# Two steps of an attention loop at a time: score, score, maxima, maxima, values, values

### Which function is being tuned?

```python
x = L0_attn_x                                   # (2, 1024, 256) f32
xn = _layernorm(x, axis=-1)
# attention: 32 query heads, 8 key/value heads, D = 8
Q = _apply_rope((xn @ Wq.T).reshape(b, s, H, D), cos, sin)
K = _apply_rope((xn @ Wk.T).reshape(b, s, KVH, D), cos, sin)
V = (xn @ Wv.T).reshape(b, s, KVH, D)
K, V = jnp.repeat(K, 4, axis=2), jnp.repeat(V, 4, axis=2)
scores = jnp.einsum('bqhd,bkhd->bhqk', Q, K) / math.sqrt(D)
probs = jax.nn.softmax(scores, axis=-1)
out = jnp.einsum('bhqk,bkhd->bqhd', probs, V).reshape(b, s, H * D) @ Wo.T
# ffn: a shared expert and 8 routed ones, top 2 of a router
shared = jax.nn.silu(xf @ shared_gate) * (xf @ shared_up) @ shared_down
gated = jax.nn.silu(jnp.einsum('nd,edf->enf', xf, w_gate))
up = jnp.einsum('nd,edf->enf', xf, w_up)
y = jnp.einsum('enf,efd->end', gated * up, w_down)
x = x + out + shared + jnp.einsum('ne,end->nd', combine, y)
```

### What does the change do?

Each pass of the loop that makes JOBS now lists two steps: both score jobs, the turn if one falls in the pair, both maxima jobs, both values jobs. The jobs and their number are the same; all engines follow the new order, and so does the assignment of banks.

```diff
-    for i in range(STEPS + LAG):
-        if i < STEPS:
-            jobs.append(("score", i))
-        if i % KT == TURN_AT and i // KT + 1 < KV:
-            jobs.append(("turn", i // KT + 1))
-        if LEAD + i < MAXIMA:
-            jobs.append(("max", LEAD + i))
-        if i >= LAG:
-            jobs.append(("values", i - LAG))
+    for first in range(0, STEPS + LAG, 2):
+        both = (first, first + 1)
+        jobs += [("score", i) for i in both if i < STEPS]
+        jobs += [("turn", i // KT + 1) for i in both if i % KT == TURN_AT and i // KT + 1 < KV]
+        jobs += [("max", LEAD + i) for i in both if LEAD + i < MAXIMA]
+        jobs += [("values", i - LAG) for i in both if i >= LAG]
     return jobs + [("out", t) for t in range(OT)]
```

### Where does the old version spend its time?

The page is one execution under the profiler, slowest core; times in us unless marked ns, Lnnn a source line. Parts: engine busy times, 40 slices in busy tenths (PEclk is TensorE's granted clock), DMA queues, the critical chain, the costliest instruction groups (busy, mean ns, idle before and its releaser), DMA issues.

```text
span 162.1 us, 2836 instructions; the slowest of 8 cores (160.6 to 162.1 us)
## 1 busy us (share of the span) xinstructions
PE 147.1 (91%) x1090; PEld 69.9 (43%) x1090; DVE 121.7 (75%) x168; ACT 98.2 (61%) x154; POOL 64.4 (40%) x83
## 2 busy tenths in 40 slices
PE   6729899575999799999999999999999999999993
PEld 2217789563778233323323233332333322322992
DVE  1897699899689997877878778788778775360652
ACT  3117555440344877886976976877886887898000
POOL 8950372898103999707506605704702002000000
PEclk9975899876599999999999999999999999999999
DMA  4999443530049976000010000002000000011001
GB/s 135 220 310 328 165 157 97 165 73 0 4 135 231 143 171 264 4 32 0 0 35 1 0 32 4 0 32 65 4 30 2 0 9 30 0 36 49 32 20 67
DMA packets 10974, 12.50 MB, mean 77 GB/s; under 512 B 1216, under 2 KB 8912, under 8 KB 10704
## 3 DMA queue, kind: packets, MB, share of 16 engines
q1 hardware_dynamic: 10960, 12.31, 27.2%
HBM read 9.41 MB, written 2.89 MB: 76 GB/s over the span
## 4 chain that ended last, share of the span: by engine, by line
PE 76%; DVE 13%; ACT 4%; issue 2%; DMA 2%; ACTq 0%
PE psum L897 22%; PE psum L869 21%; PE psum L847 17%; PE psum L881 5%; PE psum L920 5%; PE psum L790 2%; DVE xn L610 2%; DMA res<-x 2%; DVE rope_b L647 1%; ACT xnT L469 1%; PE psum L858 1%; PE psum L780 1%; DVE rank L670 1%; PE psum L815 1%; PE psum L904 1%
## 5 line engine op out<-in xcount | busy, mean ns | idle before, releaser
L714 DVE TENSOR_REDUCE unit_max<-psum 128x2 f32<-128x1024 f32 (+1 forms) x73 | 78.1, 1090 | 17.4 <-PE psum L847 16.7
L545 ACT ACTIVATE probs<-psum 128x1024 f32<-128x1024 f32 (+1 forms) x75 | 66.2, 899 | 19.3 <-PE psum L869 17.0
L847 PE MATMUL psum<-k_stack,q_stack 128*128 128x512 bf16 x128 | 38.9, 391 | 2.9 <-DVE gu L683 2.8
L897 PE MATMUL psum<-probs,v_aug 128*32 128x256 f32 x512 | 40.7, 391 | 0.2 <-ACT probs L545 0.2
L869 PE MATMUL psum<-q_stack,k_stack 128*128 128x512 bf16 x128 | 39.1, 384 | 1.0 <-ACT gu L528 0.6
L397 POOL CAST neg_parts<-neg_max 128x8 bf16<-128x8 f32 x8 | 1.8, 219 | 56.3 <-DVE neg_max L721 56.2
L897 PEld LDWEIGHTS psum<-probs,v_aug 128*32 128x32 f32 x512 | 10.2, 108 | 26.1 <-issue 20.4
L847 PEld LDWEIGHTS psum<-k_stack,q_stack 128*128 128x128 bf16 x128 | 12.1, 99 | 17.4 <-DVE gu L683 3.5
L869 PEld LDWEIGHTS psum<-q_stack,k_stack 128*128 128x128 bf16 x128 | 7.5, 97 | 27.4 <-issue 21.8
L881 PE MATMUL psum<-x_high,w_gu_high 128*128 128x256 f32 x40 | 13.6, 341 | 1.8 <-POOL w_gu_low L386 1.8
L386 POOL TENSOR_TENSOR w_gu_low<-gu,w_gu_high 128x512 fp32r<-128x512 f32 x10 | 13.2, 1354 | 4.6 <-DVE w_gu_high L619 4.6
(11 more groups left out here) (93 smaller groups left out, 147.2 us busy)
## 6 DMA issues: line engine op xcount, KB each, us to landing
gu<-wgu SPq DMA_DIRECT2D x10, 256.0 KB, 8.3
w_dn<-wdn SPq DMA_DIRECT2D x1, 1280.0 KB, 7.6
res<-x SPq DMA_DIRECT2D x4, 256.0 KB, 4.7
xn<-weights_by_expert SPq DMA_DIRECT2D x1, 1024.0 KB, 6.8
heads_out<-heads SPq DMA_DIRECT2D x8, 128.0 KB, 1.7
q_stack<-q_stacks SPq DMA_DIRECT2D x8, 96.0 KB, 6.3
k_stack<-k_stacks SPq DMA_DIRECT2D x16, 48.0 KB, 6.2
q_stacks<-parts SPq DMA_DIRECT2D x1, 384.0 KB, 4.3
```

What stands on the lines that cost most here:

```text
L545: act.activation(probs[:, i % PSLOTS, part * BLK:(part + n) * BLK], psum[:, bank:bank + n, :].rearrange("p b n -> p (b n)"), ACT.Exp, scal ...
L714: nc.vector.tensor_reduce(unit_max[:, g % 2, a * OT + qt, part:part + n, kh], psum[:, bank:bank + n, :], AX.X, ALU.max).then_inc(max_done, 1)
L847: last = nc.tensor.matmul(pb((PLACE["max", m] + t) % RING), q_stack[:, g, t, a, qt * P:(qt + 1) * P], k_stack[:, g, kh * BLK:(kh + 1) * BL ...
L897: last = nc.tensor.matmul(pb(COLLECT)[h * VW:(h + 1) * VW, 0:OWN], v_aug[:, g, kt, :], probs[:, i % PSLOTS, t * BLK + a * OWN:t * BLK + (a ...
```

### How long did it take before?

| | us |
|---|---|
| median of 2 runs (lowest, highest) | 163.96 (163.76, 164.17) |
| profiled execution; span of its slowest core | 164.02; 162.1 |
| TensorE busy over the span | 147.1 (91%) |
| VectorE, ScalarE, GpSimd busy | 121.7, 98.2, 64.4 |
| 104 to 120 us: TensorE, VectorE, ScalarE busy, of 16.00 | 16.00, 12.93, 12.49 |
| from the first values job that starts at 64.55 to the one eight steps on, at 77.08 | 12.53 |
| share of the chain that ended last: values, score, maxima matmuls | 22%, 21%, 17% |

### What was expected?

TensorE was taken to bound the loop. Six turned pairs lose about 3.9 us, groups add some tenths, ordinary pairs gain next to nothing, the tail nothing: 163.96 + about 3.7 gives 167.6 us, range 165.2 to 169.4.

### What happened to the run time?

Slower: a run takes 1.1% more time than it did.

The changed kernel takes 165.56 us in the median (165.03 to 166.00, 11 runs), the kernel before 163.80 us (163.24 to 164.27, 10 runs). The ratio is 1.011, with a 95% interval of 1.009 to 1.013: about 1.8 us longer, which is clear of the noise but stays within the 2% that would make it slower by the metric. The profiled execution took 165.09 us, with a span of 163.2 us on its slowest core.

The account below looks back on a forecast made before the run.

Parts of the forecast that it names:

- the two waits: In the loop: TensorE waits for a bank held by the pair's first exponential, and for row copies following both exponentials.
- An ordinary pair gains next to nothing: Pairs of steps without a turn: the wait for the first score job's bank makes them about 3.05 us, against 3.08 before.
- A turned pair loses 0.6 to 0.7 us: Six pairs with a turn: next score job not before about 3.9 us, against 3.3 before; about 3.9 us lost in all.
- Some tenths more a group, for split exponentials and the reduction that closes a group: In each group of maxima: the closing reduction and the split exponentials add some tenths of a us.
- The tail without maxima is bound by its exponentials and gives nothing: End of the loop, steps without maxima jobs: exponentials bound it, so the doubled order saves nothing there.

### Why was the prediction right or wrong?

The prediction said 167.6 us, 3.6 us longer than before. Measured were 165.56 us, 1.8 us longer. The direction and the two waits were right. Two terms of its sum failed: the loss of the six pairs of steps with a turn, put at 3.9 us and measured at 2.5, and the end of the loop, put at nothing and measured at 0.93 us saved.

**The main cause.** Doubling saves TensorE about 0.24 us per two steps. Before, it took 3.08 us for them without a gap. Two values jobs in a row take 1.00 us instead of 2 x 0.57, and there is one change from maxima to values, 0.53 us, instead of two. Two waits take back more than that. The four jobs of an ordinary pair (two score, two maxima) need eight banks and the ring has seven, so the last maxima matmul needs a bank of the pair's own first score job, and waits for its exponential: the pair takes 3.04 us and not 2.84. In each of the six turned pairs the next score job waits until ScalarE has done two exponentials and the row copies one after the other: 3.70 to 3.75 us, against 3.30 before. With the first exponential in two instructions and its first bank released early, the kernel took 162.07 us; with the copies shared between ScalarE and VectorE, 162.81 us; with both, 159.57 us, 4.2 us faster than the kernel before. So the saving was real, and these two waits turned it into a loss. Against the kernel before, the six turned pairs cost 2.5 us, the first pairs of the loop 0.4, and the pair with the last turn, whose rows VectorE copies, 0.3; the ordinary pairs gave back 0.4 and the steps without maxima 1.2. That makes the 1.6 to 1.7 us by which the loop is longer.

**An ordinary pair gains next to nothing (forecast about 3.05 us).** Right: 3.04 to 3.05 us, and 3.11 where the first exponential was split. The reason given, the bank of the first score job, was the one shown: with that bank released early such a pair took 2.84 us, in a few cases 2.90.

**A turned pair loses 0.6 to 0.7 us.** Right in kind, too large in size: it lost 0.40 to 0.45. This is the largest step that failed. The prediction added the times of single instructions, 0.64 us to the first exponential, 2 x 1.02 and 1.18 for the copies, to 3.86, and called it about 3.9. In a row they overlap: two exponentials took 1.94 us instead of 2.04 (2.00 where one was split), and the copies began 0.12 us before the second one had ended. With 0.05 us up to the next score job that gives the measured 3.70 and 3.75. The Trainium skill, "ScalarE: Activation LUTs", in its section "What ACT_TABLE_LOAD costs", says that ACTIVATEs in a row overlap by about 93 ns; the trace's 0.10 us agrees. Six pairs were put at 3.9 us and lost 2.5: 1.4 us of the error, about 0.8 of it the overlap and the rest rounding up, since 3.86 against 3.30 is 3.4 us for six. The sum has a flaw of its own: 3.9 and some tenths a group can make 3.7 only if the twenty ordinary pairs give back 0.03 us each, a term that it does not name.

**Some tenths more a group, for split exponentials and the reduction that closes a group.** Nearly absent: the pairs with that reduction took 3.04 or 3.05 us as well. In one of them VectorE needed 2.42 us for the reductions of the two maxima jobs and 0.17 for the closing one, and was still idle for 0.42 us after it. Only three ordinary pairs in five groups, those whose first exponential was split, took 3.11 us.

**The tail without maxima is bound by its exponentials and gives nothing.** Wrong: it was 0.93 us shorter (8.61 instead of 9.54 from step 56 to the last values job). Before, TensorE bound it, without a gap, at 1.11 us a step, where a single exponential takes 1.02; even at that price the term was not nothing. The doubled values brought TensorE to 1.97 us a pair, and ScalarE kept up, with its last eight exponentials in 7.91 us without a gap. Only the last values job waited for its exponential, 0.23 us (0.17 before).

**What was left out.** The prediction put the late start of the next group down to the place of the row copies in ScalarE's order. That was half of it. A pair with a turn takes nine of the ring's places and the ring has seven banks, so the next score job also needs the banks of the pair's second score job. With the copies moved back between the exponentials the kernel took 167.06 us, 1.5 us longer: the wait went over to the exponential, and the pair took 3.94 to 4.00 us. The first eight steps lost 0.8 us, double a later group's 0.36. In their second pair a score matmul waited 0.31 us for an exponential and a maxima matmul 0.31 us for a reduction. That the first pair has no values jobs behind it is a likely reason; no run took that apart.

The two largest misses have different roots. For the turned pairs single durations were added where ScalarE's instructions follow one another; for the end of the loop the engine that bound it was taken to be ScalarE, where the trace of the kernel before shows TensorE without a gap.

### What carries over to other kernels?

When jobs share a ring of buffers, a new order changes who waits for whom even where no job changes: count the places, and name for each job the owner that many places back. Grouping jobs of one kind saves changes on the engine that runs them, but the jobs in between had also covered the latency of the reader; group only the kind that has the saving (here the values jobs alone took the kernel from 163.75 to 162.02 us, the whole group of kinds to 165.56). Look stretch by stretch where such a gain arises: three quarters of that gain came from the last 16 of the 64 steps, 12 of which have no maxima jobs; in the others a wait for a bank took most of the saving back. If the order is grouped anyway, release a shared buffer in the pieces in which it is needed, and give copies that another engine waits for to whichever has idle time at that point; here the two together brought the grouped order to 159.57 us.

### What did the runs show of the hardware?

- Changing between the 128x128 bf16 matmuls and the 128x32 f32 ones costs time on both sides: maxima to values 0.53 us against 0.44 from one bf16 job to the next, and a values job 0.57 against 0.43 behind another. The Trainium skill, "TensorEngine Tiling (Array Packing)", Key Properties, says that changing the tiling mode drains TensorE. The trace agrees with a cost at each change, 0.09 and 0.14 us; the type of the operands changes there too, and no run told the two apart.
- Instructions in a row are cheaper than single ones: exponentials of 128x1024 took 1.02 us alone and 1.94 for two, reductions 1.22 alone and 2.36 for two.
- TensorE mostly went on 0.05 us after what it waited for (copy of the rows ended at 92.22, matmul at 92.28; exponential at 100.03, weight load at 100.08). In the kernel with the copies between the exponentials, where the score job had waited for the rows first and for its bank next, it was 0.15 us (93.73 to 93.88); why stays open.
